# The second opening load issued by ScalarE instead of SyncE, in an eight-core graph attention kernel

## The chip, the cores and the metric

The kernel runs on all 8 cores of one Trainium2 chip, each core with its own copy of the program and its own share of the rows. The metric is the device time of the slowest core in microseconds (us), here 399.3 as the median of 3 runs (399.29 to 399.51). Engines are named as the profile names them: PE is TensorE's matmul, PEld its weight load, ACT is ScalarE, DVE is VectorE, POOL is GpSimd, SP is SyncE; a "q" behind a name (SPq) is the engine's instruction queue, where its DMA issues stand.

## The reference

With x of 2048 x 256 and adj of 2048 x 2048 (float32), and eight heads:

```
q = (x @ Wq).reshape(8, 2048, 256);  k, v likewise
a = q k^T / 16 + adj + adj
a = where(adj == 0, -1e6, a);  a = softmax(a);  a = where(adj == 0, 0, a)
out = (a v).transpose(1, 0, 2).reshape(2048, 2048) @ Wout
result = layernorm(x + out, eps 1e-5)
```

The reshape to heads is a plain reshape of the 2048 x 2048 product, so head h is made of 256 rows of x, and each of the eight column blocks of Wk and Wv (256 wide) gives every eighth key of a head.

## The kernel before, in words

Core c holds the query rows c, c + 8, c + 16, ... (256 of each head). The heads are worked on in four pairs, and the keys of a pair in four groups of two column blocks, which makes sixteen steps. One list, ITEMS (line 203, from the function schedule), holds all the work in order; PE, ACT, DVE and POOL each walk through it and do the parts that are theirs, so within an engine the order of work is fixed.

Matmuls keep float32 accuracy by a split: ACT copies an operand to a rounded high part (split_load, line 526, for loads; hi_part, line 531, for products), DVE or POOL subtract it to get the low part, and PE multiplies in three passes (lines 582 to 584). At the very start PE does not wait for splits. Its first work is:

1. WARM_UP (5) multiplications of an identity (line 758), which wait only for POOL's first instructions.
2. The first queries: item ("q", 0, 0) and then ("q", 0, 1), by first_query (lines 598 to 608), on the raw float32 loads. Each waits at lines 601 and 602 for its operands: the first needs Wq and x^T of head 0, the second needs Wq and x^T of head 1. ACT then copies each product to the high part of qt (line 531).
3. first_groups (lines 610 to 621, matmuls at 590, 594, 595), which needs the first query and block 0 of Wk, split by ACT (line 526) and DVE (line 807). After that come the other groups, the scores, and so on.

All loads are issued by SP in the order of LOADS (line 44). The first four loads, x^T of head 0, Wq, block 0 of Wk and x^T of head 1, travel as two transfers of 512 KB (the array `first`, DOUBLE = 4, line 412): transfer 0 holds x^T of head 0 and Wq, transfer 1 holds block 0 of Wk and x^T of head 1. Each has its own semaphore (loaded, line 330). Behind them SP issues the remaining blocks of Wk and the adjacency chunks, 256 KB each (lines 414 and 416). ACT issues no DMA; its first instruction in the profile is the load of its function table, and its first computation is the split of block 0 of Wk (line 526), which waits for transfer 1.

Of the kernel before, what the change touches and what calls it, by code (L numbers as in the profile page):

```python
# [51 lines left out]
HOMES = [("slot", 5 + n) for n in range(11)] + [("slot", 12 + n) for n in range(4)]  # L52
# [173 lines left out]
def build(nc, first, operands, x_res, adj, out):  # L226
# [3 lines left out]
    with ExitStack() as ctx:  # L230
        def sb(name, shape, dt=F32):
            return ctx.enter_context(nc.sbuf_tensor(name, shape, dt))
# [16 lines left out]
        scores = sb("scores", [P, SLOTS, BANK])  # L249
# [65 lines left out]
        def two(ap):  # L315
            return ap.rearrange("p (a b) -> p a b", a=2)
# [4 lines left out]
        def raw_of(n):  # L321

            kind, k = HOMES[n]
            return scores[:, k, :] if kind == "slot" else raw[:, k, :]

        def before_at_home(n):

            return [m for m in range(n) if HOMES[m] == HOMES[n]]

        def loaded(n):  # L330

            n = n // 2 * 2 if n < DOUBLE else n
            return home_loaded[HOMES[n]], 16 * (len(before_at_home(n)) + 1)

        def wait_for_split(eng, n):

            done = sum(splitter(m) == splitter(n) and SPLIT_NO[m] <= SPLIT_NO[n] for m in range(len(LOADS)))
            eng.wait_ge(split_ready[splitter(n)], done)

        def load_parts(n):  # L340
            kind, k = LOADS[n]
            if kind == "early":
                return [early_xt(part)[:, :, k % PAIR * ROWS:(k % PAIR + 1) * ROWS] for part in range(2)]
            if kind == "xt":
                return [xt[:, part, :, k % PAIR * ROWS:(k % PAIR + 1) * ROWS] for part in range(2)]
            if kind == "xr":
                return [xr[:, part, k % PAIR, :, :] for part in range(2)]
            if kind == "wq":
                return [wq_split[:, part, :, :] for part in range(2)]
            if kind == "wout":  # L350
                return [wout_of(k)[:, part, :, :] for part in range(2)]
            split = wk_split if kind == "wk" else wv_split
            return [split[:, part, :, k * HIDDEN:(k + 1) * HIDDEN] for part in range(2)]
# [10 lines left out]
        def wout_of(h):  # L364

            return wq_split if h >= WQ_HOME_FROM and h % 2 else wout_split
# [5 lines left out]
        def item_parts(x):  # L372

            if x[0] == "q" and x[1] == 0:
                cols = slice(x[2] * ROWS, (x[2] + 1) * ROWS)
                return [qt[:, part, :, cols] for part in range(2)], two(bank_of(x)), Q_SCALE
            if x[0] == "q":
                return [qt[:, part, x[2], :] for part in range(2)], bank_of(x), Q_SCALE
            if x[0] == "g":
                return [group_tile(x[1])[:, part, x[3], x[2], :] for part in range(2)], bank_of(x), 1.0  # L380
            cols = slice(x[2] * ROWS, (x[2] + 1) * ROWS)
            return [tt[:, part, x[3], :, cols] for part in range(2)], two(bank_of(x)), 1.0
# [9 lines left out]
        def chunk_slot(s, c):  # L392

            return slot(s, c % KC, c // KC)
# [9 lines left out]
        @block.sync  # L404
        def _(sp):
            adj_after = {("wk", 3): (0, 2), ("wk", 5): (2, 4), ("wk", 7): (4, 8)}
            for n, load in enumerate(LOADS):
                if before_at_home(n):
                    wait_for_split(sp, before_at_home(n)[-1])
                if n < DOUBLE:  # L410
                    if n % 2 == 0:
                        sp.dma_start(scores[:, HOMES[n][1]:HOMES[n][1] + 2, :], first[n // 2]).then_inc(loaded(n)[0], 16)
                    continue
                sp.dma_start(raw_of(n), operands[n - DOUBLE]).then_inc(loaded(n)[0], 16)
                for k in range(*adj_after.get(load, (0, 0))):
                    sp.dma_start(bias[:, k, :], adj[k]).then_inc(adj_loaded[k], 16)
                if load == ("xt", 3):
                    sp.wait_ge(mask_counted, CHUNKS)
                    sp.wait_ge(bias_ready, CHUNKS)
                    sp.dma_start(y[:, :, :], x_tiles).then_inc(y_loaded, 16)  # L420
            for i in range(TILES):
                sp.wait_ge(out_ready, i + 1)
                sp.dma_start(out_tiles[i], y[:, i, :]).then_inc(stored, 16)
            sp.wait_ge(stored, 16 * TILES)
# [85 lines left out]

        @block.scalar
        def _(act):
            def split_load(n):
                kind, k = LOADS[n]
                act.wait_ge(*loaded(n))
                if kind == "xt" and k >= PAIR:
                    act.wait_ge(bank_full, BANK_NO["s", k // PAIR * GROUPS - 1, 1, k % PAIR] + 1)
                if kind == "xr" and k >= PAIR:
                    act.wait_ge(bank_full, BANK_NO["t", k // PAIR * GROUPS - 1, k % PAIR, 1] + 1)
                if kind == "wout" and wout_of(k) is wq_split:  # L520
                    before = ("q", PAIRS - 1, 1) if k < HEADS - 1 else ("out", k // PAIR - 1, 1, 1)
                    act.wait_ge(bank_full, BANK_NO[before] + 1)
                elif kind == "wout" and k:
                    before = k - 1 if wout_of(k - 1) is wout_split else k - 2
                    act.wait_ge(bank_full, BANK_NO["out", before // PAIR, before % PAIR, 1] + 1)
                nc.scalar.activation(load_parts(n)[0], two(raw_of(n)), ACT.Copy).then_inc(split_hi_ready, 1)

            def hi_part(x):
                dst, src, factor = item_parts(x)
                act.wait_ge(bank_full, BANK_NO[x] + 1)  # L530
                nc.scalar.activation(dst[0], src, ACT.Copy, scale=factor).then_inc(hi_ready, 1)  # L531

            def exponential(s, c):
                act.wait_ge(shifted, s * 4 + c + 1)
                k = chunk_slot(s, c)
                nc.scalar.activation(scores[:, k, :], scores[:, k, :], ACT.Exp, scale=2.0).then_inc(exp_ready, 1)  # L536

            def hi_probability(s, c):
                act.wait_ge(exp_ready, s * 4 + c + 1)
                if s:  # L540
                    act.wait_ge(bank_full, BANK_NO["t", s - 1, c // KC, KC - 1] + 1)
                else:
                    act.wait_ge(bank_full, BANK_NO["q", 1, 1] + 1)
                nc.scalar.activation(pt[:, c, 0, :], scores[:, chunk_slot(s, c), :], ACT.Copy  # L544
                                     ).then_inc(pt_hi_ready, 1)

            def scale_counts():

                act.wait_ge(mask_counted, CHUNKS)
                counts = ot_acc[:, :, 0].unsqueeze(1).broadcast_to([P, PAIR, TILES])  # L550
                nc.scalar.activation(masked.rearrange("p (h i) -> p h i", h=PAIR), counts, ACT.Copy, scale=1.0 / BIG
                                     ).then_inc(masked_ready, 1)

            for x in ITEMS:
                if x[0] == "split":
                    split_load(x[1])
                elif x[0] == "floor":
                    scale_counts()
                elif x[0] in SPLIT:
                    hi_part(x)  # L560
                elif x[0] == "exp":
                    exponential(*x[1:])
                    if x[1] % GROUPS == 1 and x[2] == 3:
                        act.wait_ge(masked_arg_ready, x[1] // GROUPS + 1)
                        nc.scalar.activation(masked_exp[:, :], masked_arg[:, :], ACT.Exp
                                             ).then_inc(masked_exp_ready, 1)
                elif x[0] == "hi":
                    hi_probability(*x[1:])
                elif x[0] == "ot":
                    p, m = x[1:]  # L570
                    act.wait_ge(ot_full, p * KC + m + 1)
                    nc.scalar.activation(ot_of(0, m), ot_acc[:, m, :], ACT.Copy).then_inc(ot_hi_ready, 1)
            for i in range(TILES):
                act.wait_ge(var_ready, i + 1)
                nc.scalar.activation(std[:, i:i + 1], var_eps[:, i:i + 1], ACT.Sqrt).then_inc(std_ready, 1)
# [416 lines left out]
```

## Time and profile before

| | |
|---|---|
| median of 3 runs | 399.3 us |
| the profiled execution | 399.05 us |
| its span (slowest core, core 1) | 397.3 us |
| spans of the eight cores | 394.4 to 397.3 us |
| PE busy in the span | 386.1 us (97%) |
| DVE, ACT, POOL busy | 268.5, 178.3, 199.8 us |
| HBM read and written by the core | 13.63 and 0.26 MB |

The span runs from a core's first to its last recorded instruction; the profiled execution lasts 1.75 us longer than the span of its slowest core. Times in the rows are counted from the start of the span of the core that is shown.

### The profile page before, as it was taken

To read this page: it belongs to the slowest core of one execution; us is meant where nothing else is said; L and a number is where in the kernel's file an instruction comes from. 1 tells how busy PE (TensorE), PEld (TensorE's weight loads), DVE (VectorE), ACT (ScalarE), POOL (GpSimd) and SP (SyncE) were. 2 spreads that over 40 slices of the span, in tenths; PEclk is the share of its full clock that TensorE was granted. 3 is DMA by queue.
4 is the path that set the end of the run, shared out by engine and by line. 5 is a ranking of instruction groups with operands and counts; after the bars stand their busy time and mean duration, and the time that the engine had idled before them with its cause. 6 is when DMAs were issued, how large, how long until landed. Compare 5 with 4: busy or idle time off the path is not lost.

```text
span 397.3 us, 4839 instructions; the slowest of 8 cores (394.4 to 397.3 us)
## 1 busy us (share of the span) xinstructions
PE 386.1 (97%) x1786; PEld 319.0 (80%) x1786; DVE 268.5 (68%) x395; ACT 178.3 (45%) x324; POOL 199.8 (50%) x135
## 2 busy tenths in 40 slices
PE   6999999999999999999999999999999999999993
PEld 5888887888888888888888888888888888778883
DVE  0687798955756487864857467785685658986536
ACT  2643316836163424734435233772616231775532
POOL 0394413693869621883654820678190941034380
PEclk9999999999999999999999999999999999999999
DMA  7932002120110221100000011020000001000000
GB/s 175 301 107 79 2 1 79 55 53 2 30 50 2 53 54 54 26 27 2 0 2 0 0 47 61 27 54 0 0 2 1 0 8 47 2 0 0 2 0 26
DMA packets 7638, 14.19 MB, mean 36 GB/s; under 512 B 832, under 2 KB 1344, under 8 KB 7616
## 3 DMA queue, kind: packets, MB, share of 16 engines
q1 hardware_dynamic: 7616, 13.90, 12.5%
q8 instruction: 14, 0.23, 0.2%
q14 instruction: 8, 0.07, 0.1%
HBM read 13.63 MB, written 0.26 MB: 35 GB/s over the span
## 4 chain that ended last, share of the span: by engine, by line
PE 92%; DVE 5%; DMA 1%; ACT 1%; issue 0%; POOL 0%; DVEq 0%
PE ring L582 23%; PE ring L584 22%; PE ring L583 22%; PE ot_acc L582 7%; PE ot_acc L584 7%; PE ot_acc L583 7%; PE ring L605 2%; DMA scores<-first 1%; PE ring L751 1%; DVE y L908 1%; DVE running_max L842 1%; DVE scores L835 1%; DVE tt L813 0%; DVE scores L874 0%; PE shift_row L751 0%
## 5 line engine op out<-in xcount | busy, mean ns | idle before, releaser
L475 POOL TENSOR_TENSOR pt<-scores,pt 128x512 fp32r<-128x512 f32 x44 | 70.4, 1632 | 55.7 <-ACT pt L544 55.7
L813 DVE SCALAR_TENSOR_TENSOR tt<-ring,tt 128x512 fp32r<-128x512 f32 x72 | 49.6, 689 | 36.2 <-ACT tt L531 36.0
L813 DVE SCALAR_TENSOR_TENSOR gt<-ring,gt 128x512 fp32r<-128x512 f32 x56 | 38.3, 690 | 49.6 <-ACT gt L531 49.5
L531 ACT ACTIVATE gt<-ring 128x512 fp32r<-128x512 f32 x56 | 33.2, 596 | 83.8 <-PE ring L584 83.7
L531 ACT ACTIVATE tt<-ring 128x512 fp32r<-128x512 f32 x72 | 42.7, 598 | 59.7 <-PE ring L584 59.6
L463 POOL TENSOR_TENSOR running_sum<-running_sum,scores 128x1024 f32<-128x1024 f32 x24 | 57.6, 2399 | 12.0 <-DVE pt L879 11.0
L835 DVE TENSOR_TENSOR scores<-ring,bias 128x512 f32<-128x512 f32 x64 | 43.3, 689 | 14.1 <-PE ring L584 12.3
L582 PE MATMUL ot_acc<-tt,wv_split 128*128 128x512 f32 x128 | 50.4, 393 | 0.6 <-DVE tt L813 0.6
L582 PE MATMUL ring<-pt,xr 128*128 128x512 f32 x128 | 50.0, 391 | 0.3 <-DVE pt L879 0.3
L582 PE MATMUL ring<-qt,wk_split 128*128 128x512 f32 (+1 forms) x128 | 50.0, 391 | 0.2 <-POOL wk_split L442 0.2
L584 PE MATMUL ot_acc<-tt,wv_split 128*128 128x512 f32 x128 | 49.9, 390 | 0.0
L583 PE MATMUL ot_acc<-tt,wv_split 128*128 128x512 f32 x128 | 49.9, 390 | 0.0
L584 PE MATMUL ring<-pt,xr 128*128 128x512 f32 x128 | 49.8, 389 | 0.0
L583 PE MATMUL ring<-pt,xr 128*128 128x512 f32 x128 | 49.8, 389 | 0.0
L584 PE MATMUL ring<-qt,wk_split 128*128 128x512 f32 (+1 forms) x128 | 49.4, 386 | 0.0
L583 PE MATMUL ring<-qt,wk_split 128*128 128x512 f32 (+1 forms) x128 | 49.4, 386 | 0.0
L582 PE MATMUL ring<-gt,xt 128*128 128x512 f32 x112 | 43.9, 392 | 0.0
L584 PE MATMUL ring<-gt,xt 128*128 128x512 f32 x112 | 43.6, 389 | 0.0
L583 PE MATMUL ring<-gt,xt 128*128 128x512 f32 x112 | 43.6, 389 | 0.0
L874 DVE TENSOR_TENSOR scores<-scores,shift_row 128x512 f32<-128x512 f32 x64 | 41.3, 679 | 1.9 <-PE shift_row L751 1.6
L536 ACT ACTIVATE scores<-scores 128x512 f32<-128x512 f32 x64 | 37.5, 625 | 9.5 <-DVE scores L874 9.4
L842 DVE TENSOR_TENSOR running_max<-running_max,scores 128x1024 f32<-128x1024 f32 x24 | 40.2, 1674 | 0.8
(127 smaller groups left out, 622.6 us busy)
## 6 DMA issues: line engine op xcount, KB each, us to landing
raw<-operands SPq DMA_DIRECT2D x28, 256.0 KB, 2.7
scores<-operands SPq DMA_DIRECT2D x11, 256.0 KB, 8.5
bias<-adj SPq DMA_DIRECT2D x8, 256.0 KB, 10.2
scores<-first SPq DMA_DIRECT2D x2, 512.0 KB, 5.9
y<-x_res SPq DMA_DIRECT2D x1, 256.0 KB, 2.9
out<-y SPq DMA_DIRECT2D x2, 128.0 KB, 1.7
```

The costliest lines, as they stand in the source:

```text
L463: nc.gpsimd.tensor_tensor(running_sum[:, :, :, :], slots_of(s, 0) if first else running_sum[:, :, :, :], slots_of(s, kt), ALU.add).then_in ...
L475: nc.gpsimd.tensor_tensor(pt[:, c, 1, :], scores[:, chunk_slot(s, c), :], pt[:, c, 0, :].bitcast(F32), ALU.subtract).then_inc(pt_ready["po ...
L531: nc.scalar.activation(dst[0], src, ACT.Copy, scale=factor).then_inc(hi_ready, 1)
L536: nc.scalar.activation(scores[:, k, :], scores[:, k, :], ACT.Exp, scale=2.0).then_inc(exp_ready, 1)
L582: nc.tensor.matmul(dst, lhs(1), rhs(0), start=first, stop=False)
L583: nc.tensor.matmul(dst, lhs(0), rhs(1), start=False, stop=False)
L584: return nc.tensor.matmul(dst, lhs(0), rhs(0), start=False, stop=last)
L605: last = nc.tensor.matmul(two(bank_of(x))[:, m, :], two(raw_of(LOAD_NO["wq", 0]))[:, kc, m * P:(m + 1) * P], two(raw_of(LOAD_NO["xt", h])) ...
L813: nc.vector.scalar_tensor_tensor(out=dst[1], in0=src, scalar=factor, in1=dst[0].bitcast(F32), op0=ALU.mult, op1=ALU.subtract).then_inc(ban ...
L835: nc.vector.tensor_tensor(scores[:, n, :], bank_of(x), bias[:, k, :], ALU.add).then_inc(bank_free, 1)
L842: settled(nc.vector.tensor_tensor(running_max[:, hs, :, :], slots_of(s, 0)[:, hs] if first else running_max[:, hs, :, :], slots_of(s, kt)[ ...
L874: nc.vector.tensor_tensor(two(scores[:, k, :]), two(scores[:, k, :]), row, ALU.subtract).then_inc(shifted, 1)
```

## The change

The loop over the loads on SP issues only transfer 0 of the two large ones; transfer 1 is issued by ACT, as the first statement of its program. Destination, source and semaphore are the same. SP's other loads follow in the same order, with one issue fewer ahead of them.

```
                 if n < DOUBLE:
-                    if n % 2 == 0:
+                    if n == 0:
                         sp.dma_start(scores[:, HOMES[n][1]:HOMES[n][1] + 2, :], first[n // 2]).then_inc(loaded(n)[0], 16)
                     continue
...
         @block.scalar
         def _(act):
+            act.dma_start(scores[:, HOMES[2][1]:HOMES[2][1] + 2, :], first[1]).then_inc(loaded(2)[0], 16)
+
             def split_load(n):
```

## Rows read from the trace of the kernel before

**Rows 1.** Page: busy time by engine, and the last chain by engine.
```profile
PE 386.1 (97%) x1786; PEld 319.0 (80%) x1786; DVE 268.5 (68%) x395; ACT 178.3 (45%) x324; POOL 199.8 (50%) x135
PE 92%; DVE 5%; DMA 1%; ACT 1%; issue 0%; POOL 0%; DVEq 0%
```

**Rows 2.** Chain of waits, core 1, in order of time: start us, us, what.
```profile
0.73 4.98 DMA scores<-first
5.84 6.09 PE ring L605 x16
```

**Rows 3.** Spans and mean granted clock of four cores.
```profile
core 1: 397.3 us, clock 0.999
core 2: 396.1 us, clock 0.999
...
core 6: 394.4 us, clock 0.998
core 7: 396.0 us, clock 0.998
```

**Rows 4.** Timeline, core 1: start us, us, engine, line, what [idle before, releaser].
```profile
0.73 0.84 SPq L412 DMA_DIRECT2D scores<-first  x2
0.73 1.28 ACT L526 ACT_TABLE_LOAD   x1 [0.73 <-PEq L985]
1.62 1.67 SPq L414 DMA_DIRECT2D scores<-operands  x3
1.65 2.47 PE L758 MATMUL ring<-ident 128*128 128x128 f32 x10 [1.65 <-POOL ones L433]
5.84 6.09 PE L605 MATMUL ring<-scores 128*128 128x256 f32 x16 [1.72 <-DMA scores<-first]
7.94 0.63 ACT L526 ACTIVATE wk_split<-scores 128x512 fp32r<-128x512 f32 x1 [5.92 <-DMA scores<-first]
9.63 0.60 ACT L531 ACTIVATE qt<-ring 128x512 fp32r<-128x512 f32 x1 [1.07 <-PE ring L605]
11.98 0.60 ACT L531 ACTIVATE qt<-ring 128x512 fp32r<-128x512 f32 x1 [1.75 <-PE ring L605]
12.47 0.62 ACT L526 ACTIVATE wk_split<-scores 128x512 fp32r<-128x512 f32 x1
```

**Rows 5.** Timeline, core 6.
```profile
4.26 5.03 PE L605 MATMUL ring<-scores 128*128 128x256 f32 x16
...
7.21 0.63 ACT L526 ACTIVATE wk_split<-scores 128x512 fp32r<-128x512 f32 x1 [5.21 <-DMA scores<-first]
9.33 0.60 ACT L531 ACTIVATE qt<-ring 128x512 fp32r<-128x512 f32 x1 [1.00 <-PE ring L605]
```

**Rows 6.** Timeline, core 7.
```profile
5.54 5.20 PE L605 MATMUL ring<-scores 128*128 128x256 f32 x16 [1.42 <-DMA scores<-first]
...
8.12 0.63 ACT L526 ACTIVATE wk_split<-scores 128x512 fp32r<-128x512 f32 x1 [6.11 <-DMA scores<-first]
9.05 0.60 ACT L531 ACTIVATE qt<-ring 128x512 fp32r<-128x512 f32 x1 [0.31 <-PE ring L605]
10.78 0.60 ACT L531 ACTIVATE qt<-ring 128x512 fp32r<-128x512 f32 x1 [1.13 <-PE ring L605]
```

**Rows 7.** Timeline, core 2.
```profile
5.11 5.80 PE L605 MATMUL ring<-scores 128*128 128x256 f32 x16 [0.97 <-DMA scores<-first]
...
10.95 0.60 ACT L531 ACTIVATE qt<-ring 128x512 fp32r<-128x512 f32 x1 [1.45 <-PE ring L605]
```

**Rows 8.** Instructions of lines 412 and 605, core 1: ns min/median/max; then issue to landing.
```profile
L412 SPq DMA_DIRECT2D scores<-first x2: 377/398/419, 0.7 to 1.2; - x2
DMA to landing us min/median/max: 5.0/5.9/6.8
...
L605 PE MATMUL ring<-scores x16: 379/634/764, 5.8 to 11.6; 128*128 128x256 f32 x16
```

**Rows 9.** Stretches, core 1: us, PE, PEld, DVE, ACT, POOL busy, PEclk, DMA share, GB/s.
```profile
2.00:3.00 1.00, 1.00 (x6) 1.00 (x6) 0.00 (x0) 0.01 (x1) 0.00 (x0) 1.00 0.86 209
3.00:4.00 1.00, 1.00 (x6) 0.83 (x4) 0.00 (x0) 0.00 (x0) 0.00 (x0) 1.00 1.18 283
...
10.00:11.00 1.00, 1.00 (x5) 0.80 (x4) 0.69 (x1) 0.23 (x1) 0.00 (x0) 1.00 1.12 373
```

**Rows 10.** Page: DMA issues by line, KB each, median us to landing; then the queue.
```profile
raw<-operands SPq DMA_DIRECT2D x28, 256.0 KB, 2.7
scores<-operands SPq DMA_DIRECT2D x11, 256.0 KB, 8.5
q1 hardware_dynamic: 7616, 13.90, 12.5%
```

More of the change, by code:

```diff
@@ L410, in _ @@
                 if n < DOUBLE:
-                    if n % 2 == 0:
+                    if n == 0:
                         sp.dma_start(scores[:, HOMES[n][1]:HOMES[n][1] + 2, :], first[n // 2]).then_inc(loaded(n)[0], 16)
@@ L512, in _ @@
         def _(act):
+            act.dma_start(scores[:, HOMES[2][1]:HOMES[2][1] + 2, :], first[1]).then_inc(loaded(2)[0], 16)
             def split_load(n):
```

## The prediction

> **What bounds the kernel now.** I read the page first: PE is busy 97% of the span and carries 92% of the chain that ended last [rows 1]. A load can only matter where that chain is not on PE, and the chain in order of time shows where: its first piece is the transfer of `first`, 4.98 us, and then PE's line 605, the two raw queries [rows 2]. So the time of the opening is: landing of transfer 0, then two queries on PE, then everything else.
>
> How far does a change there reach the end? The eight cores are eight trials of the same program with different landings. I read the spans [rows 3] against the moment at which ACT takes over the second query (its second copy to qt, line 531), which is the end of the queries. Core 1: 11.98, span 397.3, so 385.3 behind it [rows 3, 4]. Core 2: 10.95 and 396.1, 385.1 [rows 3, 7]. Core 6: 9.33 and 394.4, 385.1 [rows 3, 5]. Core 7: 10.78 and 396.0, 385.2 [rows 3, 6]. The rest of the kernel is constant to 0.2 us over a spread of 2.65, so a microsecond lost or won before that copy is lost or won at the end, and nothing later absorbs it. The time is that of the core whose queries end last.
>
> That moment is itself a sum: the start of line 605 (transfer 0 landed) and the length of the two queries. Core 1: 5.84 + 6.14 = 11.98. Core 2: 5.11 + 5.84. Core 6: 4.26 + 5.07. Core 7: 5.54 + 5.24 [rows 4 to 7]. The length differs because the matmuls of line 605 take between 379 and 764 ns each, a factor of two [rows 8]. The granted clock reads 1.00 in the stretches from 2 to 4 us [rows 9], the upper of its two levels (2.4 GHz), so that column does not show the difference; the durations look like the lower level (1.2 GHz) first and the upper one later. Ahead of line 605 PE had run its warm-up, on core 1 until 4.12, and then stood idle 1.72 us for the transfer [rows 4].
>
> Transfer 1 is not on this path. The second query needs it, but core 1 has it by 7.94 (ACT's split starts then, released by it) and the first query ends only at 9.63; core 7 has 8.12 against 9.05 [rows 4, 6].
>
> **The change part by part.**
>
> *SP issues one transfer fewer ahead of its other loads.* The two issues take 0.84 us together, so those behind them start about 0.42 earlier than 1.62 [rows 4]. Nothing is won by it: the first user of such a load, the split of the next block of Wk at 12.47, stands behind ACT's second qt copy and shows no wait [rows 4]. What this costs as more traffic early on is counted below.
>
> *ACT's issue.* ACT has only the table load (0.73, 1.28 us) and then idles 5.92 us until transfer 1 lands [rows 4]. One issue of about 0.4 us [rows 8] ahead of the table load ends that load near 2.4 instead of 2.01, under a cover of over 5 us: cost nothing. Without that cover it would cost 0.4.
>
> *Transfer 1 starts earlier and on another queue.* It would start at 0.73 beside transfer 0, not 0.42 behind it. Being off the path with 0.9 to 1.7 us of slack, it wins nothing by being early.
>
> *What it does to transfer 0.* Today the trace has a single queue for data [rows 10], in which transfer 0 stands ahead of transfer 1. No row shows two such queues at once, so I bound the cost from both sides. Below: transfer 0 lands as now (or a little earlier, which is a rival). Above: it lands when both have landed. On core 1 the landings are 0.73 + 5.0 = 5.7 and 1.16 + 6.8 = 7.9 [rows 8]; line 605 starts 0.1 after the first. So transfer 0 can lose up to 2.2 us. Which end? The engines are not waiting for work: their share is 0.86 and 1.18 in the first two microseconds of data [rows 9], and a load that flies alone lands after 2.7 us where the early ones, issued on top of each other, take 8.5 at half the size of ours [rows 10]. What is moved for transfer 1 in that time is then taken from transfer 0. If both queues are served in turn, both end almost together. Transfer 0 keeps at most a head start of one issue, 0.42 of the 3.7 us from 2.0 (first data) to 5.7, a ninth of its bytes; then it ends when all but a ninth of transfer 1 is moved, 0.11 x 2.2 = 0.25 us before 7.9: at 7.65 instead of 5.7. I take this end.
>
> The Trainium skill, page "DMA: Bandwidth & Descriptors", section "Queues, rings and completion order", says that SP and ACT each own one ring on each of the same 16 engines and that an engine goes round-robin between the rings, packet by packet; its section "Issuing engines are not separate DMA queues" says that issuing from two engines saves only the issue time. No row here shows that alternation; by it the sum stays at 7.65, and without it the sum would be that of the first rival.
>
> *What it does to the queries.* PE would stand idle longer ahead of line 605: 7.65 - 4.12 = 3.5 us on core 1. The lengths with an idle time of about 1 us or more are 5.84, 6.14 and 5.24 [rows 4, 6, 7], mean 5.74. Below it is core 6's 5.07, which had almost no idle time [rows 5]; above, both queries at the pace of core 1's first (5.84 to 9.63, 3.79) would take 7.6. I take 5.74, the nearest rows.
>
> *Sum.* Core 1: 7.65 + 5.74 = 13.4 against 11.98, later by 1.4. Core 7, whose transfer 1 lands last: 8.12 - 0.25 + 5.74 = 13.6, which is 1.6 later than the 11.98 that sets the time today. Between them 1.5 us. The profiled execution is 397.3 + 1.75 = 399.05; it would be 400.55. The median of the runs is 0.25 higher, so the forecast is 399.3 + 1.5 = 400.8 us. Its own range: with transfer 0 landing only half-way to the bound (6.8) and a length of 5.74, 12.5, or 0.5 more, 399.8; with 8.0 and a length of 6.7 (half-way between 5.74 and 7.6), 14.7 or 2.7 more, 402.0.
>
> **The rivals.**
>
> *Transfer 0 keeps its place (no change).* Its descriptors are written first and each engine works on what came first. Then the landing stays 5.7, and transfer 1 with a slack of 0.9 or more changes nothing: 399.3, within 0.4 either way. For it: SP's two issues follow each other without a gap, 0.84 for two of about 0.4 [rows 4, 8], so the making of descriptors could be the step that orders the transfers. Against it: at 5.0 us from issue to landing, the 0.4 of the issue is a small lead. The skill, page "Perfetto Trace Analysis", section "DMA Instruction — HWDGE (DVE, Sync)", says that the unit which generates descriptors is shared and locked for exclusive use by one issuer; by that ACT's issue would queue behind SP's or ahead of it. No row here shows two issuers; it raises this rival's chance a little.
>
> *Two queues fill the engines better (faster).* The first two microseconds move 209 and 283 GB/s where 373 is reached later [rows 9]. If a second queue brings the start to 373 GB/s, both transfers (1.05 MB) need 2.8 us from 2.0, and with half a microsecond for the last pieces transfer 0 lands at 5.3 instead of 5.7. The place is line 605 of the slowest core: with 0.4 less idle time core 1 could also have the length of core 7 (5.24), and its queries end at 5.4 + 5.24 = 10.65; then core 2 with 10.95 sets the time, 1.0 earlier: 398.3. It decides from a throughput at which the whole 1.05 MB is through before 5.7, that is 1.05 MB in 3.2 us or some 330 GB/s net of the last pieces. Against it: only 0.86 to 1.18 of share at 209 to 283 GB/s, so the engines have little idle time to fill, and eight cores draw at once.
>
> *The table load goes ahead of the DMA.* Then ACT issues at 2.01 and transfer 1 lands about 1.3 later, 9.4 on core 7, up to 0.35 past the first query's end there (9.05), and by a further 1 us if it shares with SP's next loads; core 7's queries end at 11.1 to 12.2. Transfer 0 shares for the last part of its flight, some 0.5 us. Together about 399.7. For it: the load stands at 0.73, at the very start, with no wait on data [rows 4]. Against it: it belongs to line 526, which comes after the issue.
>
> **How the numbers follow.** Forecast 0.70, transfer 0 keeps its place 0.16, faster 0.08, table load first 0.06. A measurement of this kernel can tell about 0.2%, 0.8 us, from no change; the runs shown spread over 0.2. Of the forecast's share nine tenths lie above 400.1, of the table load's a quarter: slower 0.65. Within 0.2%: the rest of these, and most of the first rival, 0.26. Faster: 0.09. The range from 398.9 to 402.0 leaves out most of the faster rival and the upper end of the forecast; the likeliest case by itself has 399.8 to 402.0.
>
> **What would show it.** In the profile after: line 605 starts near 7.6 instead of 5.84 on core 1, and later than now on all cores; a second data queue has 128 x 4 KB packets; the landing of `first` from SP takes nearly 7 us, and that from ACT about as long; the second qt copy stands at 12.6 to 14 on the slowest core; and the span is still 385.2 us longer than that copy. The step on sharing is wrong if line 605 starts at 4.1 to 5.9 as now; the constant 385.2 is wrong if the span does not follow the copy; the step on the queries' length if that leaves 5.1 to 6.7.

## The result, and the profile after

The changed kernel takes 401.76 us (median of 6 runs, 401.23 to 402.11) against 399.36 before (399.30 without one slow run of 446.75; the ratios here leave slow runs out, the medians do not). The ratio is 1.006 with a 95% interval of 1.0047 to 1.0072: slower by 2.5 us, where 1.5 was forecast. The profiled execution took 401.85, its slowest core 400.0.

Spans of three cores of the kernel after (they stand beside [rows 3]):

```profile
core 1: 400.0 us, clock 0.995
...
core 4: 400.0 us, clock 0.999
core 5: 396.9 us, clock 0.998
```

The chain of waits of core 4, now the slowest: start us, us, what. It answers to [rows 2]:

```profile
0.73 7.88 DMA scores<-first
8.61 0.14 issue
8.75 6.10 PE ring L607 x16
```

The landing of transfer 0, 4.98 us before, takes 7.88. The timeline of the same core, to be read beside [rows 4] (lines behind the inserted statement are two higher, so 607 is the 605 of before, and 533 the 531):

```profile
0.72 0.40 ACTq L513 DMA_DIRECT2D scores<-first  x1
...
0.73 0.38 SPq L412 DMA_DIRECT2D scores<-first  x1
1.16 1.99 SPq L414 DMA_DIRECT2D scores<-operands  x3
1.16 1.28 ACT L528 ACT_TABLE_LOAD   x1 [1.16 <-PEq L987]
...
8.75 6.10 PE L607 MATMUL ring<-scores 128*128 128x256 f32 x16 [4.62 <-DMA scores<-first]
8.80 0.63 ACT L528 ACTIVATE wk_split<-scores 128x512 fp32r<-128x512 f32 x1 [6.37 <-DMA scores<-first]
...
12.53 0.60 ACT L533 ACTIVATE qt<-ring 128x512 fp32r<-128x512 f32 x1 [3.10 <-PE ring L607]
...
14.88 0.60 ACT L533 ACTIVATE qt<-ring 128x512 fp32r<-128x512 f32 x1 [1.75 <-PE ring L607]
```

Both transfers are issued within 0.01 us of each other, and their first users, PE's line 607 and ACT's split, start 0.05 apart: 8.75 and 8.80. In the kernel before these two were 2.1 us apart on core 1, 5.84 and 7.94. Idle time of PE ahead of the queries rose from 1.72 to 4.62, and the second copy to qt stands at 14.88 instead of 11.98. The rest is as it was: 400.0 - 14.88 = 385.1.

The queues of the page after: packets, MB, share; then issues, KB, us to landing. They answer to [rows 8, 10]:

```profile
q1 hardware_dynamic: 7472, 13.37, 11.2%
q10 hardware_dynamic: 144, 0.52, 0.4%
...
scores<-first ACTq DMA_DIRECT2D x1, 512.0 KB, 8.1
scores<-first SPq DMA_DIRECT2D x1, 512.0 KB, 7.9
```

The new queue carries exactly transfer 1, and the two transfers have one time to landing, 7.9 and 8.1, where before it was 5.0 and 6.8. Over all eight cores the start of the queries went from 4.08 to 5.84 (mean 4.91) to 6.25 to 8.75 (mean 7.63), their length from a mean of 5.41 to 6.14. The sum, 3.45 us, is what the mean of the spans rose by, 395.5 to 398.9.

### The profile page after: what moved, and what is told of

Same layout as the page of the kernel before. It is cut to its first block, busy times and chain, and to the rows that moved or that the text cites. A ratio compares the mean times of both kernels' runs of the same rounds, so it can differ in the third digit from the quotient of the medians.

```text
span 400.0 us, 4839 instructions; the slowest of 8 cores (396.9 to 400.0 us)
## 1 busy us (share of the span) xinstructions
PE 386.0 (96%) x1786; PEld 319.0 (80%) x1786; DVE 268.5 (67%) x395; ACT 178.1 (45%) x324; POOL 199.7 (50%) x135
## 4 chain that ended last, share of the span: by engine, by line
PE 92%; DVE 5%; DMA 2%; ACT 1%; issue 0%; POOL 0%; DVEq 0%
PE ring L584 22%; PE ring L586 22%; PE ring L585 22%; PE ot_acc L584 7%; PE ot_acc L585 7%; PE ot_acc L586 7%; DMA scores<-first 2%; PE ring L607 2%; PE ring L753 1%; DVE y L910 1%; DVE running_max L844 1%; DVE scores L837 1%; DVE tt L815 0%; DVE scores L876 0%; PE shift_row L753 0%
## 5 line engine op out<-in xcount | busy, mean ns | idle before, releaser
L837 DVE TENSOR_TENSOR scores<-ring,bias 128x512 f32<-128x512 f32 x64 | 43.3, 689 | 14.1 <-PE ring L586 12.2
```

What stands on the lines that cost most here:

```text
L837: nc.vector.tensor_tensor(scores[:, n, :], bank_of(x), bias[:, k, :], ALU.add).then_inc(bank_free, 1)
```

## The experiments

All ratios are to the kernel before, run beside the experiment. In the text "start" is the start of the raw queries on PE, as a range or mean of the eight cores of the profiled execution, and "length" the time from there to ACT's second copy to qt. Four runs first take the cause apart.

**The issuers swapped** (e1_swap): transfer 0 from ACT, transfer 1 from SP.

```
-                    if n == 0:
+                    if n == 2:
...
-            act.dma_start(scores[:, HOMES[2][1]:HOMES[2][1] + 2, :], first[1]).then_inc(loaded(2)[0], 16)
+            act.dma_start(scores[:, HOMES[0][1]:HOMES[0][1] + 2, :], first[0]).then_inc(loaded(0)[0], 16)
```

> Transfer 0 (x^T of head 0, Wq) is issued by ScalarE and transfer 1 by SyncE, the reverse of the changed kernel. Theory S (each DMA engine serves the two queues in turn, so the two transfers end together whoever issues which): the raw queries start at 6 to 8.8 us as in the changed kernel, time 401.8 within 0.6. Theory A (a load from ScalarE's queue is served worse, SyncE's issue order stays the better): the raw queries start later still, by 0.5 us or more, 402.4 or above. Theory C (the other loads of SyncE, starting 0.42 us earlier, are what crowds transfer 0): transfer 0 is now free of them in its own queue and lands earlier than in the changed kernel, 400.8 or below.

Measured: 402.81, ratio 1.0089 (1.0071 to 1.0106). Start 6.55 to 9.17, mean 7.75. The time is in the range of theory A, but the mean start is only 0.1 above that of the changed kernel, not 0.5. What is worse is single cores, here core 0:

```profile
0.72 0.41 ACTq L513 DMA_DIRECT2D scores<-first  x1
0.73 0.37 SPq L412 DMA_DIRECT2D scores<-first  x1
7.50 0.63 ACT L528 ACTIVATE wk_split<-scores 128x512 fp32r<-128x512 f32 x1 [5.06 <-DMA scores<-first]
9.17 6.71 PE L607 MATMUL ring<-scores 128*128 128x256 f32 x16 [5.04 <-DMA scores<-first]
```

SP's transfer is in use at 7.50, ACT's only at 9.17. On three cores ACT's lands 1.1 to 1.6 us behind SP's, on five 0.2. So the sharing is there whichever way they are issued, and the one on ACT's queue ends last. What theory C forecast did not come, but this run alone does not settle it: in the records of single packets, 72 to 241 packets of SP's other loads are through before transfer 0's last one, so it was not free of them.

**One queue, transfer 1 first** (e2_order).

```
                     if n % 2 == 0:
-                        sp.dma_start(scores[:, HOMES[n][1]:HOMES[n][1] + 2, :], first[n // 2]).then_inc(loaded(n)[0], 16)
+                        m = 2 - n
+                        sp.dma_start(scores[:, HOMES[m][1]:HOMES[m][1] + 2, :], first[m // 2]).then_inc(loaded(m)[0], 16)
```

> Everything is issued by SyncE again, in one queue, but transfer 1 ahead of transfer 0. Theory S (only the late landing of transfer 0 costs, by whichever way it comes): transfer 0 lands where transfer 1 landed in the kernel before (6.9 to 8.1 us, up to 8.8 on a bad core), the raw queries run at the low pace for most of their length, time 401.2 to 402.0. Theory A (the second queue or ScalarE's issue has a cost of its own): the part of the loss that belongs to the second queue is gone, 400.6 or below.

Measured: 401.54, ratio 1.0075 (1.0049 to 1.0101), start 6.39 to 8.23, mean 7.35. The slowest core, 7:

```profile
7.98 6.69 PE L606 MATMUL ring<-scores 128*128 128x256 f32 x16 [3.85 <-DMA scores<-first]
...
14.71 0.60 ACT L532 ACTIVATE qt<-ring 128x512 fp32r<-128x512 f32 x1 [2.35 <-PE ring L606]
```

The same loss with no second queue. What costs is that transfer 0 lands with or after transfer 1; the queue is one way to bring that about.

**Half as much beside it** (e3_half): ACT issues block 0 of Wk alone, SP x^T of head 1 behind transfer 0.

```
+                    if n == 3:
+                        sp.dma_start(raw_of(n), first[1][:, 1, :]).then_inc(loaded(n)[0], 16)
...
-            act.dma_start(scores[:, HOMES[2][1]:HOMES[2][1] + 2, :], first[1]).then_inc(loaded(2)[0], 16)
+            act.dma_start(raw_of(2), first[1][:, 0, :]).then_inc(loaded(2)[0], 16)
```

> Transfer 1 is cut into its two halves of 256 KB: ScalarE issues block 0 of Wk at once, SyncE issues x^T of head 1 behind transfer 0. Theory S (what is moved for the other queue is taken from transfer 0): half the bytes beside it, half the delay. The raw queries start some 1.0 to 1.6 us later than in the kernel before instead of 2.7 (mean of the cores), time 400.2 to 400.9. Theory A (a second queue in use costs by itself): as the changed kernel, 401.5 or more. Theory C (crowding by SyncE's early loads): no change to the changed kernel either, 401.5 or more.

Measured: 401.32, ratio 1.0057 (1.004 to 1.0074), start 6.13 to 7.89, mean 6.86. The delay of the start is 1.95 us against 2.72, less than with the whole transfer but more than the half that theory S had: a delay by the bytes alone does not explain it, and the time stays above the range given. The trace's records of single packets (up to 4 KB of data each, and 4 bytes for each of the 16 increments of a semaphore) show two parts.

The data are shared. In the changed kernel, 113 to 123 of the 128 data packets on ACT's queue are through when transfer 0's last data packet ends, at 6.53 us in the mean of the cores. In the two runs below in which ACT's data come later (e4_wait, e10_later) it is 0 to 5 of them, and transfer 0's last data packet ends at 4.18 and 4.38.

The increments take their turn too. Transfer 0's landing, its last increment, follows its own last data packet by 0.57 to 1.59 us in the changed kernel and by 0.45 to 1.53 here, but by 0.36 to 0.70 in those two runs. It is not held until the other queue is through. On core 4 of the changed kernel the last increment packets of transfer 0 start at 8.08 to 8.20, each as a data packet of ACT's queue ends, and ACT's last data packets follow them, to 8.36; each increment is recorded 0.34 to 0.41 after its packet, the last at 8.61. Set against the means of those two runs, some 2.2 of the 2.7 us are shared data, and 0.5 is the wait of the increments for their turn.

The Trainium skill, page "DMA: Bandwidth & Descriptors", section "Queues, rings and completion order", says that the increment of the semaphore is a strongly ordered write, which lands only after every earlier write of that DMA engine, across its queues. These runs agree and do not test it: transfer 0's last increments come behind data packets of ACT's queue that were taken before them and ahead of its last ones, and in the swapped run SP's landing came ahead of ACT's last packet on three cores, by 0.8 to 1.3 us.

**No sharing** (e4_wait): ACT waits for transfer 0 before it issues.

```
+            act.wait_ge(*loaded(0))
             act.dma_start(scores[:, HOMES[2][1]:HOMES[2][1] + 2, :], first[1]).then_inc(loaded(2)[0], 16)
```

> As the changed kernel, but ScalarE waits for transfer 0 to land before it issues transfer 1. Theory S: transfer 0 flies with SyncE's small loads behind it in its own queue and lands as in the kernel before, the raw queries start at 4.1 to 5.9 us. Transfer 1, issued at 4 to 5.8, lands at about 8 to 10, so the second query may wait up to 1 us on the slow core: 399.3 to 400.6. Theory C (SyncE's loads that now start 0.42 us earlier crowd transfer 0): the raw queries still start 1 us or more later than before, and the second query waits on top: 401.5 or more.

Measured: 405.75, ratio 1.0171 (1.0156 to 1.0187). Start 4.27 to 5.50, mean 4.77: the first half of theory S holds, transfer 0 is back where it was, and SP's loads behind it, starting 0.42 us earlier, do not delay it, so theory C falls. The time missed by 5 us, for the other transfer, as the chain of core 4 shows:

```profile
0.73 4.63 DMA scores<-first
...
5.38 8.66 DMA scores<-first
...
14.18 2.04 PE ring L608 x4
```

Issued at 5.38, transfer 1 needs 8.66 us, behind and between eight loads that SP had issued already. The second query waits for it until 14.18. I had allowed 1 us.

Four more runs look at the two terms, landing and length.

**SP holds all else until transfer 0 has landed** (e5_hold).

```
+                    if n == 1:
+                        sp.wait_ge(*loaded(0))
                     continue
```

> The kernel before, with SyncE waiting for transfer 0 to land before it issues transfer 1 and all else. Theory S1 (in one queue, what stands behind transfer 0 takes nothing from it): the raw queries start at 4.1 to 5.8 us as before, mean 4.9; transfer 1 lands some 4 us later, at 8 to 9.5, so the second query starts late by 0 to 1 us: 399.0 to 400.5. Theory S2 (what is in flight behind it in the same queue also slows it): the raw queries start earlier, mean 4.3 or less, no core above 5.0, and the time is 397.8 to 399.0.

Measured: 400.22, ratio 1.0018 (1.0002 to 1.0033). Start 4.02 to 5.09, mean 4.50: between the two theories, 0.4 below the kernel before, and the slowest core at 5.09 instead of 5.84. The gain is lost at the second query, which on four cores waits for transfer 1 until 9.34 to 9.75. Core 5:

```profile
4.73 4.89 DMA scores<-first
...
9.75 3.62 PE ring L607 x8
```

**More warm-up, changed kernel** (e6_warm), `WARM_UP = 16` for 5.

> The changed kernel with 16 instead of 5 warm-up products of the identity, so that TensorE is busy until about the landing of transfer 0. Theory L (the two raw queries take 5.4 to 6.7 us instead of 3.4 because the engine stood idle for 2 to 4.6 us ahead of them): their length falls to 3.4 to 4.5 us, the start stays at 6 to 8.8, time 1.5 to 2.7 us below the changed kernel in the same call (near 399.5). Theory D (the length comes from the operands or from float32 itself, not from the idle time): length and time as in the changed kernel, or longer by what the warm-up overruns.

Measured: start 6.96 to 8.23, mean 7.71, as in the changed kernel; length 3.66 to 3.73 on all eight cores instead of 5.44 to 6.74. Theory L holds against theory D: the length is set by what PE did ahead of the queries. It is not the idle time alone, since 0.86 and 1.06 us of it on two cores here still leave 3.73.

The trace's clock records show what it comes through: a stretch without a record reads 1.00 in the views, as in [rows 9], and the first record of a core, at 1.00, begins at 7.0 to 10.7 us in the kernel before, at 9.7 to 14.1 in the changed one and at 4.5 to 7.8 here. Where it begins, the matmuls of the queries go from one in 0.43 us to one in 0.22 (core 1 of the kernel before at 10.7), which is the step from the lower level (1.2 GHz) to the upper (2.4 GHz); here that comes before the queries start. PE's row for the queries, core 3:

```profile
7.73 3.62 PE L607 MATMUL ring<-scores 128*128 128x256 f32 x16
```

The time is another matter: 419.40 (five executions at 419.14 to 419.43, one at 454.10), 1.051 of the 399.16 beside it. In the profiled execution cores 2 to 5 have spans of 395.7 to 396.8, where the changed kernel had 396.9 to 400.0. Cores 0, 1, 6 and 7 have 416.2 to 417.4. The stretches of core 7 and then of core 3, with the columns of [rows 9], show the difference in the granted clock:

```profile
20.00:100.00 80.00, 80.00 (x337) 66.04 (x336) 56.89 (x82) 31.15 (x58) 42.40 (x33) 0.81 0.14 43
100.00:170.00 70.00, 70.00 (x272) 58.29 (x272) 39.12 (x51) 26.02 (x48) 33.48 (x20) 0.81 0.11 34
180.00:300.00 120.00, 120.00 (x554) 100.07 (x553) 80.70 (x117) 54.86 (x101) 68.83 (x45) 1.00 0.07 20
```

```profile
20.00:100.00 80.00, 79.79 (x380) 64.75 (x380) 62.92 (x88) 37.81 (x71) 43.95 (x35) 1.00 0.15 43
```

Core 7 is granted 0.81 of the full clock from 20 to 170 us; PE is as busy as on core 3 and gets through 337 matmuls where core 3 does 380. Behind the second copy to qt these four cores need 405.4 to 405.6 us instead of 385.

**More warm-up, kernel before** (e7_warm_before), `WARM_UP = 8`.

> The kernel before with 8 instead of 5 warm-up products. Theory L: they end near 5.6 us if all run at the low pace; the cores whose transfer 0 lands at 4.1 start up to 1.5 us later, but the raw queries get shorter, 5.4 to some 4.2 us; on the slow cores (landing 5.1 to 5.8) the whole shortening counts, so 1.0 to 1.8 us faster than before. Theory D: lengths unchanged, the start no earlier: same or up to 0.5 slower.

Measured: one execution of six at 397.61, four at 417.06 to 417.58, one at 438.75. The one at 397.61 is the profiled one: length 3.66 to 5.05, mean 4.23 against 5.41, slowest span 395.8. It is 1.5 us below the 399.16 beside it, as theory L has it. In that one every core has a mean granted clock of 0.996 or more. In the other five, two to six cores have 0.92 to 0.93 and spans of 414 to 416 us. In the run before, two to eight cores have 0.92 to 0.93 and 416 to 418 us in each of the six. The cores concerned differ from execution to execution and come in pairs (0 and 1, 2 and 3, and so on). Of thirteen executions of the kernel before beside them, twelve have 0.995 or more on every core. The warm-up is the only edit, so it brings the lower clock on; by what way, no run here shows.

**The changed kernel again** (e8_after).

> The changed kernel again, on the chip and beside the runs of this call: ratio 1.005 to 1.009 to the kernel before, raw queries starting at 6 to 9 us with a mean near 7.6, which says how far the swapped order of issuers (raw queries at 7.75 in the mean, ratio 1.0089) lies from it.

Measured: 401.60, ratio 1.007 (1.0055 to 1.0085), start 6.35 to 8.91, mean 7.45, length 5.11 to 6.63, mean 5.85. The swapped order lies 0.3 us above it in the mean start, with intervals that overlap.

The last four ask how much of a lead transfer 0 needs, and whether the opening can be made shorter.

**A later issue on ACT** (e10_later): ACT first waits for GpSimd's identity.

```
+            act.wait_ge(ident_ready, 1)
             act.dma_start(scores[:, HOMES[2][1]:HOMES[2][1] + 2, :], first[1]).then_inc(loaded(2)[0], 16)
```

> The changed kernel, but ScalarE issues transfer 1 only after GpSimd's second instruction, near 1.5 us instead of 0.73. Theory S: transfer 0 flies alone for the first part, some 0.8 us of its 3 to 3.7, and shares for the rest; raw queries start at 6.2 to 7.2 us in the mean of the cores (4.9 before, 7.5 to 7.6 changed), time 400.3 to 401.4. Rival N (whoever is first on the engines keeps its place, a lead of 0.8 us is enough): raw queries start near 5, time 399.0 to 399.8. Rival A (a second queue costs as such): 401.5 or more, start 7.5 or later.

Measured: 399.92, ratio 1.0031 (1.0017 to 1.0045). Start 4.17 to 5.70, mean 4.98. Theory S, with its partial sharing, is wrong here and rival N has the start right: issued 0.77 us later, transfer 1 takes next to nothing from transfer 0 (0 to 5 of its 128 data packets are through before transfer 0's last). Six executions took 399.5 to 400.0 and three 401.3 to 401.9; the profiled one is of the three, at 401.85. Its core 4:

```profile
1.50 0.42 ACTq L514 DMA_DIRECT2D scores<-first  x1
4.17 3.33 PE L608 MATMUL ring<-scores 128*128 128x256 f32 x8
...
8.64 1.96 PE L608 MATMUL ring<-scores 128*128 128x256 f32 x8 [1.14 <-DMA scores<-first]
```

The packet records show why so little is enough, and rival N's reason is not needed for it. The first packet of ACT's queue starts at 2.4 to 2.7 us in the changed kernel (issue at 0.73), at 4.1 to 4.7 here (issue at 1.50), and at 7.9 to 9.6 in e4_wait (issue at 4.2 to 5.4): 1.7 to 2.0, 2.6 to 3.2 and 3.8 to 5.0 us after the issue, the longer the more SP had issued ahead. Transfer 0's last data packet ends at 3.6 to 5.1 here, so it is nearly through when the other begins. Transfer 0's own first packet starts 1.0 to 1.5 after its issue. The Trainium skill, page "Perfetto Trace Analysis", section "DMA Instruction — HWDGE (DVE, Sync)", says that the unit that generates descriptors is shared and locked by one issuer at a time; the growing delay agrees with issues that are worked off one behind another, while no row shows the lock. What is left of the loss in this execution is the second query, which waits for the late transfer 1 (1.14 us on core 4, 2.30 on the slowest).

**Transfer 0 in two halves** (e9_halves), each with what one half of the contraction needs, the query's loops turned round:

```
+                    elif n < 2:
+                        half = slice(n * HIDDEN, (n + 1) * HIDDEN)
+                        sp.dma_start(scores[:, HOMES[0][1]:HOMES[0][1] + 2, half], first[0][:, :, half]).then_inc(loaded(n)[0], 16)
...
-                for m in range(KC):
-                    for kc in range(KC):
+                for kc in range(KC):
+                    if h == 0:
+                        pe.wait_ge(*loaded(kc))
+                    for m in range(KC):
```

> The kernel before with transfer 0 cut in two halves of 256 KB, each with the part of x^T and Wq that one half of the contraction needs, and the first raw query in that order, so that it starts on the first half. Theory S (the opening is the landing of what the first query waits for): the raw queries start at about 4.1 us (end of the warm-up) on all cores, the second half lands at 4.1 to 5.8 while the first is used, the queries end up to 1.0 us earlier on the slow core: 398.2 to 399.0 beside 399.2. Rival T (an early start of the full pace on all cores lowers the granted clock for a long stretch, as with more warm-up): granted clock 0.81 over some 160 us on several cores, above 410. Rival P (rows of 1 KB are moved more slowly): the halves land later, the queries end as before or later, 399.2 or above.

Measured: 400.11, ratio 1.0017 (1.0004 to 1.003). Start 3.91 to 4.71, as theory S says, but transfer 1 is now in use only at 8.0 to 9.5 and the second query waits for it; the queries end at 10.1 to 13.0. The time agrees with rival P, the cause only in part: the second half was late on two cores (PE waits 1.08 and 0.83 us for it), and the slowest core, 5, waits 0.59 for the first half and 0.62 for transfer 1, and its first clock record (see e6_warm) begins only at 14.1.

**Transfer 1 cut as well** (e11_quarters): as e9_halves, with x^T of head 1 ahead of block 0 of Wk.

```
+                    if n >= 2:
+                        m = 5 - n
+                        sp.dma_start(raw_of(m), first[1][:, m - 2, :]).then_inc(loaded(m)[0], 16)
```

> All by SyncE in one queue: the two halves of transfer 0 as in the run with halves, and transfer 1 cut into x^T of head 1 (256 KB, first) and block 0 of Wk (256 KB, behind it). Theory S (an opening is the landing of what the next query waits for; in the runs that started the first query early, the second then waited for transfer 1 at 8.0 to 9.5 us): x^T of head 1 lands at 6.5 to 8.0, the second query starts when the first ends or up to 0.5 us later, the queries end at 9.5 to 11.0 instead of 10.3 to 13.0 with halves, 397.6 to 398.8, faster than the kernel before by 0.3 to 1.5. Rival G (the making of four transfers' descriptors is what delays the later ones): x^T of head 1 lands at 8 or later, time as with halves, 399.3 to 400.5. Rival T (lower granted clock once the full pace starts early on all cores): above 410 in some executions.

Measured: 399.47, ratio 1.0001 (0.9991 to 1.0012). The queries end at 9.7 to 11.3, about as theory S says, yet nothing is won. On core 1:

```profile
8.96 0.63 ACT L529 ACTIVATE wk_split<-scores 128x512 fp32r<-128x512 f32 x1 [6.96 <-DMA scores<-first]
9.50 1.06 ACT L534 ACTIVATE qt<-ring 128x512 fp32r<-128x512 f32 x2
...
11.59 0.63 ACT L529 ACTIVATE wk_split<-scores 128x512 fp32r<-128x512 f32 x1 [1.02 <-DMA scores<-operands]
```

The split of the next block of Wk, which waited for nothing in [rows 4], now waits 1.02 us for its load, and behind the second copy the cores need 385.5 to 386.6 us instead of 385.1 to 385.3. The next loads have become the limit.

**Hold, and transfer 1 cut** (e12_hold_xt): as e5_hold, with the same cut of transfer 1.

> The run that held everything until transfer 0 had landed, with transfer 1 now cut into x^T of head 1 (first) and block 0 of Wk. Theory S: raw queries start at 4.0 to 5.1 us, x^T of head 1 lands some 2.5 to 3.5 us later, at 6.7 to 8.3, about when the first query ends (3.75 us after its start), so the second query waits little: ends at 9.4 to 10.7, 397.4 to 398.6. Rival G: what is issued after the landing comes at 9 or later on several cores as transfer 1 did (9.2 to 9.6), 399.5 to 400.9.

Measured: 399.74, ratio 1.0016 (1.0003 to 1.003). Start 4.00 to 4.99; the slowest core's queries still end at 11.98, as before, since they are 7.0 us long there. The second query waits 0.23 us at most, so rival G's reason does not hold, though the time lies in its range. What theory S missed is the clock: its first record begins at 4.9 to 6.4 us on the four cores whose queries take 4.6 to 4.9, and at 9.3 to 11.1 on the four where they take 6.1 to 7.0. No version's median beat the kernel before.

## Why the prediction was right, and where it was off

- *The time after the queries is constant, and the slowest core's queries set the time.* Right: 385.1 to 385.2 on all eight cores after, and 385.1 to 385.5 on every core of the runs that only moved the landing of transfer 0 (e1_swap, e2_order, e3_half). Runs in which other loads became late show its limit: up to 386.1 in e4_wait, 386.2 in e12_hold_xt and 386.6 in e11_quarters.
- *SP's earlier issues and ACT's table load cost nothing.* Right: the table load ends at 2.44, ACT's split waits 6.37 us more.
- *Transfer 0 is taken back to where both have landed.* The mechanism is right, the size was too small, and this term is what the forecast missed. I put the landing at 7.65 on core 1 and 7.87 on core 7; it came at 8.00 and 8.06 there, and at 8.61 on core 4, where the same working gives 7.7. Three parts of it were wrong. The bound of 2.2 us was too low: the landing moved by 2.7 in the mean of the cores. The head start of one issue, worth 0.25 us in my working, was there in the data (5 to 15 of 128 packets) but bought nothing in the landing, since the increments wait for their turn and come only 0.2 us ahead of the other transfer's. And I took one execution's landings of transfer 1 (up to 8.1) as the upper bound of a landing that differs from run to run; in three executions with both queues the slowest core started at 8.75, 8.91 and 9.17.
- *The length of the queries, 5.74.* Somewhat small: 6.14 and 5.85 in the mean of two executions, 6.13 on the slowest core. That it depends on what PE does ahead of the queries is shown by e6_warm, and the clock records there show that it comes through the moment at which the clock rises. I had read 1.00 in [rows 9] as the upper level from 2 us on; core 1's first record begins at 10.7.
- *Sum.* Core 4's 14.88 against 11.98 is 2.9 us, all of it in the landing (start at 8.75 against 5.84), where I had 1.4 to 1.6, and it passed the 12.6 to 14 that I gave for that copy. The median rose by 2.5, to the upper end of the range.
- *Rivals.* That transfer 0 keeps its place did not happen; 0.77 us of delay on ACT is enough for the same effect (e10_later), because the other data then begin when it is nearly through. Better filled engines and a table load ahead of the issue did not show.

What stays open is why ACT's transfer is so late on three cores of the swapped run, and what sets the moment at which the clock rises.

## What to carry to other kernels

Find the load that the first work waits for and keep what has slack behind it in the same queue; a second issuing engine gives a later load an equal place, and here that cost 2.5 us to save 0.4 us of an issue that nothing waited for. Holding all else back until that load had landed won nothing either (e5_hold). Before moving an issue, write down for each transfer of the opening when it lands and when it is first needed: the one without slack decides, and in this kernel each gain on it passed the wait to the next load. With several cores, take the spread of a landing over cores and executions as the bound, since the slowest core is the time.

## What the runs showed of the hardware that was not expected

- The increments that make a landing are packets that take their turn with another queue's data: 0.57 to 1.59 us between transfer 0's last data packet and its last increment with ACT's queue active, 0.36 to 0.70 where its data came later.
- From issue to first packet it took 1.0 to 1.5 us for the first transfer of all and 3.8 to 5.0 us for one issued on the other engine behind seven or eight others.
- The clock column of a stretch can read 1.00 because no clock record covers it: the queries of the kernel before ran one matmul in 0.43 us until the first record, at 7.0 to 10.7 us, and one in 0.22 after it.
- Keeping PE busy from the start made the queries 2.4 us shorter (6.14 to 3.7 in the mean) and cost 20: four of eight cores were granted 0.81 of the clock up to 170 us, in an execution whose other four cores kept 1.00 with the same program. It came in eleven of twelve executions with more warm-up, on changing pairs of cores; why on these, no run here tells.
